# A graph layer and a Mamba layer over a 10,000-node adjacency: the last 16 adjacency rows as one f32r product of 96 rows instead of a float32 product of 16

## The edit

The 16 rows are loaded three times, to partitions 0, 32 and 64 of a tile of 96 partitions whose other rows are zero. ScalarE rounds the tile to f32r, and on partitions 64 to 79 the rounded value is replaced by the remainder. The weights of these rows are laid out in the same way once for each layer, with the remainder on partitions 32 to 47. One f32r matmul with a contraction of 96 then sums the three terms. Chunk 0 of each layer keeps the float32 matmul. In the first layer VectorE forms the remainder at group 22; in the second GpSimd does, at step 11 of a round, behind ScalarE's rounding at step 10. Two memsets are added at the start.

```diff
+THIRD = 32
+THIRDS = 3 * THIRD
-        adjr = both("adjr", [REST, 2, CW])
+        adjr = both("adjr", [THIRDS, 2, CW])
+        rest_parts = both("rest_parts", [THIRDS, CW], F32R)
+        rest_raw = both("rest_raw", [THIRDS, D])
+        rest_w = both("rest_w", [THIRDS, D], F32R)
...
# SyncE, group 8 of each chunk
-                    sp.dma_start(adjr[:, par, 0:w], adj_rest[:, c * CW:c * CW + w]).then_inc(rest_in, 16)
+                    settled(sp)
+                    for k in range(3):
+                        sp.dma_start(adjr[k * THIRD:k * THIRD + REST, par, 0:w], adj_rest[:, c * CW:c * CW + w]
+                                     ).then_inc(rest_in, 16)
...
# GpSimd
+            nc.gpsimd.memset(adjr[:, :, :], 0.0).then_inc(consts, 1)
+            nc.gpsimd.memset(rest_raw[:, :], 0.0).then_inc(consts, 1)
...
+            def spread_rest(src):
+
+                for k in range(3):
+                    pool.dma_start(rest_raw[k * THIRD:k * THIRD + REST, :], src).then_inc(rest_w_in, 16)
...
+            def rest_low(f, s, n):
+
+                behind_drive(s, n)
+                if s is not None:
+                    pool.wait_ge(summed, s * NS + n)
+                pool.wait_ge(rest_hi_ready, f + NC - 1)
+                w = width(f)
+                lo = slice(2 * THIRD, 2 * THIRD + REST)
+                nc.gpsimd.tensor_tensor(rest_parts[lo, 0:w], adjr[lo, f % 2, 0:w], rest_parts[lo, 0:w].bitcast(F32),
+                                        ALU.subtract).then_inc(rest_split, 1)
...
+                    if a is not None and a >= 1 and n == 11:
+                        rest_low(a, s, n)
...
# ScalarE
+            def rest_high(c, cc):
+
+                act.wait_ge(rest_in, 48 * (cc + 1))
+                act.wait_ge(acc_full, cc)
+                w = width(c)
+                nc.scalar.activation(rest_parts[:, 0:w], adjr[:, c % 2, 0:w], ACT.Copy).then_inc(rest_hi_ready, 1)
+
+            def round_rest_w(turn):
+
+                act.wait_ge(rest_w_in, 48 * turn)
+                nc.scalar.activation(rest_w[:, :], rest_raw[:, :], ACT.Copy).then_inc(rest_w_hi, 1)
...
+                    if c >= 1 and g == 20:
+                        rest_high(c, c)
...
+                    if a is not None and a >= 1 and n == 10:
+                        rest_high(a, a + NC)
...
# VectorE
+            def rest_low(c, w):
+
+                dve.wait_ge(rest_hi_ready, c)
+                lo = slice(2 * THIRD, 2 * THIRD + REST)
+                nc.vector.tensor_tensor(rest_parts[lo, 0:w], adjr[lo, c % 2, 0:w], rest_parts[lo, 0:w].bitcast(F32),
+                                        ALU.subtract).then_inc(rest_lo_ready, 1)
+
+            def split_rest_w(turn):
+
+                dve.wait_ge(rest_w_hi, turn)
+                lo = slice(THIRD, THIRD + REST)
+                nc.vector.tensor_tensor(rest_w[lo, :], rest_raw[lo, :], rest_w[lo, :].bitcast(F32),
+                                        ALU.subtract).then_inc(rest_w_ready, 1)
...
+                    if c >= 1 and g == 22:
+                        rest_low(c, w)
...
# TensorE, end of products()
-                    nc.tensor.matmul(acc[par][:, 0:w], rest, adjr[:, par, 0:w],
-                                     start=False, stop=True).then_inc(acc_full, 1)
+                    if c == 0:
...
+                        nc.tensor.matmul(acc[par][:, 0:w], rest, adjr[0:REST, par, 0:w],
+                                         start=False, stop=True).then_inc(acc_full, 1)
+                    else:
+                        pe.wait_ge(rest_w_ready, layer + 1)
+                        if layer == 0:
+                            pe.wait_ge(rest_lo_ready, c)
+                        else:
+                            pe.wait_ge(rest_split, c)
+                        nc.tensor.matmul(acc[par][:, 0:w], rest_w[:, :], rest_parts[:, 0:w],
+                                         start=False, stop=True).then_inc(acc_full, 1)
```

More of the change, by code:

```diff
@@ L10 @@
 F32R = mybir.dt.float32r
-CONSTS = 5
+CONSTS = 7
 P = 128
@@ L198, in gnn_mamba @@
         rest_in = sem("rest_in")
+        rest_hi_ready = sem("rest_hi_ready")
+        rest_lo_ready = sem("rest_lo_ready")
+        rest_split = sem("rest_split")
+        rest_w_in = sem("rest_w_in")
+        rest_w_hi = sem("rest_w_hi")
+        rest_w_ready = sem("rest_w_ready")
         group_used = sem("group_used")
@@ L422, in _ @@
             nc.gpsimd.memset(state[:, :, :], 0.0).then_inc(consts, 1)
-            pool.wait_ge(consts, 4)
+            nc.gpsimd.memset(adjr[:, :, :], 0.0).then_inc(consts, 1)
+            nc.gpsimd.memset(rest_raw[:, :], 0.0).then_inc(consts, 1)
+            pool.wait_ge(consts, 6)
             nc.gpsimd.affine_select(out=ident[:, :], in_=ident[:, :], compare_op=ALU.not_equal, fill=1.0, base=0,
@@ L432, in _ @@
                                         ALU.subtract).then_inc(item_split, 1)
+            def spread_rest(src):
+                for k in range(3):
+                    pool.dma_start(rest_raw[k * THIRD:k * THIRD + REST, :], src).then_inc(rest_w_in, 16)
+            pool.wait_ge(item_rest_ready, 1)
+            spread_rest(item_rest[:, :])
             for dst, src in [(gcn_b_c[:, :], gcn_b.rearrange("(p a) -> p a", a=1)),
@@ L468, in add_up @@
                     pool.wait_ge(front_dve, dve_at(f, LAST_FRONT[m]))
+                if f is not None and f + 1 < NC and m == 11:
+                    pool.wait_ge(rest_split, f + 1)
                 if m == 0:
@@ L489, in gate_half @@
                 nc.gpsimd.tensor_tensor(y, y, gate[par][:, h, 0:w], ALU.mult).then_inc(gated, 1)
+            def rest_low(f, s, n):
[7 more added lines that the diff above has]
+                                        ALU.subtract).then_inc(rest_split, 1)
             def lost_half(f, h, s, n):
                 behind_drive(s, n)
+                if s is None:
+                    pool.wait_ge(rest_split, f + 1)
                 pool.wait_ge(front_act, act_at(f, "w_less_1"))
@@ L509, in one_round @@
                                                 channel_multiplier=1).then_inc(pick_cleared if k < 1 else pick_ready, 1)
+                    pool.wait_ge(node_ready, NC)
+                    pool.wait_ge(rest_w_ready, 1)
+                    spread_rest(node_h[0:REST, FULL * D:(FULL + 1) * D])
                 for n in range(STEPS):
@@ L583, in chunk0 @@
                 for g in range(NG):
+                    if c == 1 and g == 4:
+                        round_rest_w(1)
+                    if c >= 1 and g == 20:
+                        rest_high(c, c)
                     if c < 1:
@@ L683, in one_round @@
                     nc.scalar.activation(pick[:, :], pick_raw[:, :], ACT.Copy).then_inc(pick_rounded, 1)
+                    round_rest_w(2)
                     return
@@ L873, in chunk0 @@
                 for g in range(NG):
+                    if c == 1 and g == 6:
+                        split_rest_w(1)
+                    if c >= 1 and g == 22:
+                        rest_low(c, w)
                     if c < 1:
@@ L974, in one_round @@
                                             ALU.subtract).then_inc(weights_lo, 1)
+                    split_rest_w(2)
                     return
@@ L1088, in products @@
                 if step == STEPS - 1:
[L1089 to L1094, removed]
-                    nc.tensor.matmul(acc[par][:, 0:w], rest, adjr[:, par, 0:w],
-                                     start=False, stop=True).then_inc(acc_full, 1)
+                    if c == 0:
+                        pe.wait_ge(rest_in, 48 * (cc + 1))
+                        if layer == 0:
+                            pe.wait_ge(item_rest_ready, 1)
+                            rest = item_rest[:, :]
+                        else:
+                            pe.wait_ge(node_ready, NC)
+                            rest = node_h[0:REST, FULL * D:(FULL + 1) * D]
+                        nc.tensor.matmul(acc[par][:, 0:w], rest, adjr[0:REST, par, 0:w],
+                                         start=False, stop=True).then_inc(acc_full, 1)
+                    else:
+                        pe.wait_ge(rest_w_ready, layer + 1)
+                        if layer == 0:
+                            pe.wait_ge(rest_lo_ready, c)
+                        else:
+                            pe.wait_ge(rest_split, c)
+                        nc.tensor.matmul(acc[par][:, 0:w], rest_w[:, :], rest_parts[:, 0:w],
+                                         start=False, stop=True).then_inc(acc_full, 1)
             def turn_rows(c, par):
```

## The computation

```python
def graph0(user_feat, item_feat, adj, W_item, b_item, W_user, b_user):
    h = item_feat @ W_item.T + b_item
    b = user_feat @ W_user.T + b_user
    return relu(adj @ h + b)                       # adj: 10000 x 10000, features: 128

def graph1(x, adj, ...):
    h = relu(adj @ x @ gcn_w + gcn_b)
    h = layernorm(h) * ln_g + ln_b
    return mamba(h, ...)                           # d_inner 256, 16 states, scan over the 10000 rows

h = relu(layernorm(x));  x = x + graph0(h, item_feat, adj, ...)
h = relu(layernorm(x));  x = x + graph1(h, adj, ...)
```

## Baseline

| | |
|---|---|
| median of three runs | 2984.47 us (2984.3 to 2984.68) |
| profiled execution: time, span | 2984.21 us, 2982.4 us |
| PE, DVE, ACT, POOL busy over the span | 96%, 86%, 61%, 30% |
| first layer, 100 to 1160 us: PE, DVE, ACT busy; DMA | 1058.35, 879.26, 873.63 us of 1060; share 0.97, 361 GB/s |
| the same stretch, PE waiting for the split (L1075 on L867) | 1.4 us in all |
| first 12 to 16 us, DMA | 411 GB/s |
| second layer, 1330 to 2830 us: PE, DVE, ACT, POOL busy | 1487.77, 1441.24, 776.78, 750.58 us of 1500 |
| the same stretch, PE waiting for VectorE's weighting (L1157 on L950) | 11.2 us in 8 waits |
| granted TensorE clock, both stretches | 1.00 of full |
| after 2838 us: PE, DVE busy | 41.99, 131.70 us of 144 |
| POOL on 128x512 (L496), ACT copy of 128x512 (L562), mean | 1249 ns, 587 ns |

### Profiler output for the unedited kernel

One profiled execution on the slowest core, in us unless ns is written; L12 is line 12 of the kernel. 1 busy time (PEld: TensorE's weight loads), 2 busy tenths in 40 slices (PEclk: granted clock), 3 DMA queues, 4 the chain that ended last, 5 costly groups with the idle time before them and its releaser, 6 DMA issues. The chain is left out here.

```text
span 2982.4 us, 29454 instructions
## 1 busy us (share of the span) xinstructions
PE 2851.6 (96%) x9913; PEld 1792.5 (60%) x9913; DVE 2570.8 (86%) x2366; ACT 1812.5 (61%) x2449; POOL 891.9 (30%) x453
## 2 busy tenths in 40 slices
PE   8999999999999999999999999999999999999842
PEld 7788878878887887444555455445554554455521
DVE  7888888888888884049999999999999999999998
ACT  6888888878888885145555455555554555455543
POOL 5100000000000001015445454454544555545554
PEclk9999999999999999999999999999999999999955
DMA  9999999999999999788888888888888888888511
GB/s 341 356 360 361 369 364 359 369 372 356 365 369 362 361 367 328 287 292 295 297 294 293 292 295 292 312 297 297 289 295 289 300 293 309 299 296 275 182 57 38
DMA packets 232333, 911.50 MB, mean 306 GB/s; under 512 B 22131, under 2 KB 84533, under 8 KB 231669
## 3 DMA queue, kind: packets, MB, share of 16 engines
q1 hardware_dynamic: 206708, 825.81, 76.4%
q10 hardware_dynamic: 24704, 82.57, 8.1%
q0 software_dynamic: 768, 1.23, 0.1%
HBM read 898.65 MB, written 10.88 MB: 305 GB/s over the span
## 5 line engine op out<-in xcount | busy, mean ns | idle before, releaser
L1084 PE MATMUL acc<-adjb,node_h 128*128 128x512 f32 (+1 forms) x3120 | 1354.3, 582 | 0.0
L867 DVE TENSOR_TENSOR adj_lo<-adjb,adj_hi 128x1536 fp32r<-128x1536 f32 (+1 forms) x520 | 888.6, 1729 | 186.1 <-ACT adj_hi L578 183.9
L1084 PEld LDWEIGHTS acc<-adjb,node_h 128*128 128x128 f32 x3120 | 591.2, 190 | 660.8 <-issue 644.7
L475 POOL TENSOR_TENSOR ysum<-ysum,weighted 128x1024 f32<-128x1024 f32 (+1 forms) x320 | 738.3, 2307 | 745.1 <-DVE weighted L950 591.2
L578 ACT ACTIVATE adj_hi<-adjb 128x1536 fp32r<-128x1536 f32 (+1 forms) x520 | 745.4, 1451 | 188.2 <-PE acc L1077 115.8
L935 DVE TENSOR_TENSOR_SCAN hist<-decay,state,drive 128x512 f32<-128x512 f32 (+1 forms) x640 | 766.9, 1240 | 2.6 <-ACT decay L636 0.2
L1075 PE MATMUL acc<-adj_hi,item_lo 128*128 128x512 f32 (+1 forms) x1560 | 614.0, 394 | 4.9 <-DVE adj_lo L867 4.6
L1076 PE MATMUL acc<-adj_lo,item_hi 128*128 128x512 f32 (+1 forms) x1560 | 611.0, 392 | 0.0
L636 ACT ACTIVATE decay<-dt,Aneg_c 128x512 f32<-128x512 f32 (+1 forms) x640 | 418.6, 702 | 313.4 <-DVE hist L935 241.1
L1077 PE MATMUL acc<-adj_hi,item_hi 128*128 128x512 f32 (+1 forms) x1560 | 601.3, 385 | 0.0
L919 DVE TENSOR_TENSOR drive<-dtu,b_rep 128x1024 f32<-128x1024 f32 (+1 forms) x320 | 388.3, 1214 | 35.0 <-DVE hist L935 1.4
(11 more groups left out here) (135 smaller groups left out, 1811.5 us busy)
## 6 DMA issues: line engine op xcount, KB each, us to landing
adjb<-in_adj_main SPq DMA_DIRECT2D x988, 768.0 KB, 6.1
b_rep<-b_dram ACTq DMA_DIRECT2D x152, 512.0 KB, 5.7
adjb<-in_adj_last SPq DMA_DIRECT2D x52, 408.0 KB, 4.8
x_in<-in_x SPq DMA_DIRECT2D x19, 256.0 KB, 6.6
x_dram<-x_s SPq DMA_DIRECT2D x19, 256.0 KB, 6.7
x_in<-x_dram SPq DMA_DIRECT2D x19, 256.0 KB, 7.2
out_rows<-x_in SPq DMA_DIRECT2D x19, 256.0 KB, 5.7
node_h<-in_featT SPq DMA_DIRECT2D x3, 1280.0 KB, 9.0
```

What stands on the lines that cost most here:

```text
L475: nc.gpsimd.tensor_tensor(y, y, weighted[m % 2][:, :, 0:w], ALU.add).then_inc(summed, 1)
L867: nc.vector.tensor_tensor(adj_lo[:, slot, :, 0:w], adjb[:, slot, :, 0:w], adj_hi[:, k % SPLIT, :, 0:w].bitcast(F32), ALU.subtract).then_in ...
L1084: ins = nc.tensor.matmul(acc[par][:, 0:w], node_h[:, cols], adjb[:, slot, j, 0:w], start=(t == 0), stop=False)
```

## Measured

Change in run time: -1.2%.

The changed kernel takes 2949.63 us (median of four, 2948.89 to 2949.81) against 2984.57 us: 34.9 us less, ratio 0.9882 with a 95% interval of 0.9865 to 0.9899. The gain is 1.2%, small but clear of the interval. The forecast was 2954 us within 2946 to 2966.

The account below looks back on a forecast made before the run. The prediction took TensorE to set the pace in both layers; 19 us from the first layer and 11 from the second made 30, so 2984.5 - 30 = 2954 us, range 2946 to 2966.

Parts of the forecast that it names:

- TensorE sets the pace in both layers: Both layers: TensorE busy 1058 of 1060 us and 1488 of 1500, waiting there for other engines 1.4 and 11.2 us.
- First layer: 1.02 us at each boundary, 19 us: First-layer chunk boundaries: 1.71 us would become 0.69, saving 1.02 each; 18 full chunks and a narrow one give about 19.
- Second layer: 0.63 us at each of 18 boundaries, 11 us: Second-layer chunk boundaries: a 0.86 us float32 product becomes a 0.23 us f32r one, saving 0.63 at each of 18, 11 us.
- the first layer's way of reading: First-layer boundary: start-to-start time around the float32 matmul, 1.71 us, less three usual f32r distances, 0.69, gives 1.02.
- VectorE is nearly as full, but its wait shortens: Second layer: VectorE's 1.18 us wait for TensorE's dense product by way of ScalarE shortens, so most of the gain passes.
- The added copies and subtractions fit: First layer: ScalarE's added copy and VectorE's subtraction, about 0.6 us each per 56.6 us chunk, fit into some 17% idle time.
- The rival: Second layer: added GpSimd subtraction (1.27 us) and ScalarE copy (0.59) lengthen rounds by 1.9 us, 34 us; 2999 us; slower 0.02.

## Afterwards

### Why the prediction was right, and where its sum was off

**Main cause.** TensorE paced both layers, and the new closing product shortened its line of work by 1.0 us per chunk, in 17 distances between full chunks in each layer. The kernel took 2949.63 us, 34.9 less than before. About two thirds of that are the type, one f32r pass of 0.23 us for two float32 passes of 0.43: with the f32r product over 16 rows alone the kernel took 2961.66 us, 22.7 less than before. One third is the number of rows: around a matmul of only 16 rows TensorE stood still for 0.3 to 0.4 us. Going on from there to 96 rows gave the other 12.0 us, and padding the float32 product from 16 rows to 96 with zeros gave 11.2 us by itself (2973.09 us).

**"TensorE sets the pace in both layers."** Right. The distance between closing products fell from 57.72 to 56.71 us and from 85.35 to 84.36, by what TensorE's products lost around the boundary, and its waits for VectorE stayed at 11 us over some 1500.

**"First layer: 1.02 us at each boundary, 19 us."** The size was right at 1.01 us, the sum 2 us too large. At the start of the second layer's first closing product 17.25 us were won. The distance to the narrow last chunk's product fell by only 0.23 us (36.20 to 35.97); there TensorE's weight loads wait for VectorE's split in both kernels (2.9 us before, 3.5 after). In chunk 1 the changed kernel's profiled execution lost 0.7 us on an adjacency group that came late; the kernels with the same added loads and a 16-row product, float32 or f32r, did not (57.68 us, as before). The 1.02 us had been read from starts on both sides of the product, and so held the standstill without naming it. In the kernel before, the weight load of the 16-row product starts 0.36 us after the end of the load before it, and the next full one 0.76 us after that; with 96 rows there is no gap.

**"Second layer: 0.63 us at each of 18 boundaries, 11 us."** This is the step that failed. The runs show 1.00 us, and from the layer's first closing product to that of its last full chunk 34.48 - 17.25 = 17.2 us. The term was formed from typical durations of a float32 product (0.86 us) and an f32r one (0.23), which hold where 128-row products follow each other. It left out what lies between products: the weight loads on both sides of the 16-row product started 0.76 us after the end of the one before, instead of 0.24. With f32r and 16 rows the second layer's chunk took 84.76 us, 0.59 below before, close to the predicted 0.63; 96 rows took the other 0.41. Most of this stood in the rows the forecast was made from: the float32 product and the two f32r ones behind it took 1.61 us from start to start, and three f32r distances of 0.23 are 0.69, so the first layer's way of reading would have given 0.92. The excess of 6 us here and the 2 us missing in the first layer partly cancel, which is luck, and leave the 4.4 us between forecast and result.

The Trainium skill, in "TensorEngine Tiling (Array Packing)", section "Tiling Modes", lists whole-array, 64-row and 32-row modes and says that changing the mode drains TensorE. The runs agree as far as they go: a gap of 0.30 to 0.41 us per product with 16 to 64 rows among products of 128, none with 80 or 96. One thing on record speaks for a price per change and not per pass: the float32 product is two 16-row passes in a row, whose weight loads follow each other at once (0.29 us for both), and the time that 96 rows saved was no more with it (0.30 and 0.38 us in the two layers) than with the single f32r pass (0.34 and 0.41). That the gap is this change of mode was not shown by itself; longer runs of short products, or a product placed on other partitions, were not tried.

**"VectorE is nearly as full, but its wait shortens."** Right. Its wait for the dense product by way of ScalarE fell from 19.4 us in 17 waits to 3.2 in 12, which is about 1 us per round, as much as a round became shorter. Little is left of that wait: in the second layer's stretch TensorE is now busy 99% of the time and VectorE 97%.

**"The added copies and subtractions fit."** Right. With all of them in place and the old product kept, the kernel took 2985.63 us against 2984.33, ratio 1.0004 with an interval that holds 1. The rival, in which the added copy and subtraction delay VectorE by 1.9 us in each second-layer round, did not appear: the chunk distance there stayed 85.35 us, and with the new product it is 84.36.

### What to carry to other kernels

Price a matmul that differs from its neighbours from the start of the one before to the start of the one behind, and look at the idle time before its weight load: durations alone missed 0.4 of 1.0 us here. A short leftover of the contraction among full ones can cost more than one padded with zeros past 64 rows: here float32 over 16 rows padded to 96 saved 11.2 us. If the padding can hold other terms of the same sum, they cost TensorE nothing more. Before adding work to other engines, check whether the paced engine's partners have waits to give up; here VectorE's 1.18 us per round was enough for the 1.0 us gained.

### What the hardware showed

A matmul of 512 columns with a contraction of 16, 32, 48 or 64 rows, set among 128-row ones, held TensorE 0.34 us (first layer) to 0.41 us (second) longer in f32r than one of 96 rows, and in float32 0.30 to 0.38 us longer with 16 rows than with 96. The step lies between 64 and 80 rows; the counts between 16 and 96 were each seen in several chunks of one execution.
